# Moving the weight-scale passes of three ternary weight preparations into an earlier stage of a state-space and feed-forward block

### What is the reference?

```python
def _weight_quant(w):                       # one scale for the whole matrix
    scale = 1.0 / jnp.clip(jnp.mean(jnp.abs(w)), 1e-05)
    return jnp.clip(jnp.round(w * scale), -1.0, 1.0) / scale
def _bitlinear(x, w):
    return jnp.einsum('bsi,oi->bso', _act_quant(x), _weight_quant(w))

def attn(x):                                # x: 8 x 2048 x 1024
    delta = softplus(einsum('btd,ed->bte', x, Wd) + bd)
    # per feature, 16 states: state = exp(-delta*a)*state + delta*b*x ; y = sum of states
    return einsum('btd,ed->bte', y, Wo) + bo
def ffn(x):                                 # w_gate, w_up: 4096 x 1024, w_down: 1024 x 4096
    return _bitlinear(silu(_bitlinear(x, w_gate)) * _bitlinear(x, w_up), w_down)

x = x + layernorm(attn(layernorm(x)))
x = x + layernorm(ffn(layernorm(x)))
```

### Which lines change?

The preparation of a ternary weight is split into two generators, `prep_t_pass1` (absolute sum and scale) and `prep_t_pass2` (rounding, transposing, storing), each with its own load buffer. The pass 1 of all three weights now runs in stage A: two steps are emitted ahead of every `ec` block, and a loop at the stage's end would emit any that remain. The loops behind stage A run pass 2 alone. The barrier at the start of each preparation is gone; in its place the clearing of the sum waits for ACT's last instruction.

```diff
-        def prep_ternary_gen(d_wsrc, d_wT, O, I, wsc_col, name, es_w):
+        def prep_t_pass1(d_wsrc, d_wT, O, I, wsc_col, name, es_w):
+            RC, CC, IC, wv4_slice = _prep_geom(d_wsrc, O, I)
             RING = 4 if CC == 1 else 2
-            wbuf = Sx(f"{name}_buf", [128, RING, 2, 1024], F32)
+            wbuf = Sx(f"{name}_b1", [128, RING, 2, 1024], F32)
             acc = Sx(f"{name}_acc", [128, 2], F32)
+            dum = Sx(f"{name}_dum", [128, 2048], BF16)
-            sch.barrier()
             sch.add("gpsimd", lambda h: h.memset(acc[:, 0:1], 0.0),
-                    waits=[sch.chain("gpsimd")])
+                    waits=[ST("scalar"), sch.chain("gpsimd")])
...
                 sch.add("scalar",
                         lambda h, p=par: h.activation(
-                            out=tern[:].rearrange("p a b -> p (a b)")[:, 0:2048],
+                            out=dum[:],
                             in_=wbuf[:, p, :, :].rearrange("p a b -> p (a b)"),
                             func=AF.Abs, accum_out=acc[:, 1:2]),
...
             yield
+
+        def prep_t_pass2(d_wsrc, d_wT, O, I, wsc_col, name, es_w):
+            wbuf = Sx(f"{name}_b2", [128, RING, 2, 1024], F32)
+            tern = Sx(f"{name}_tern", [128, 2, I], BF16)
+            stage = Sx(f"{name}_stage", [128, IC, 256], BF16)
...
-        prep_step = make_prep_driver([(d_wg, d_tgT, DI, D, 0, "wg"),
+        prep_p1 = make_prep_driver(prep_t_pass1,
+                                   [(d_wg, d_tgT, DI, D, 0, "wg"),
+                                    (d_wu, d_tuT, DI, D, 2, "wu"),
+                                    (d_wdn, d_tdT, D, DI, 4, "wdn")])
+        prep_step = make_prep_driver(prep_t_pass2,
+                                     [(d_wg, d_tgT, DI, D, 0, "wg"),
                                       (d_wu, d_tuT, DI, D, 2, "wu")])
-        prep_step2 = make_prep_driver([(d_wdn, d_tdT, D, DI, 4, "wdn")])
+        prep_step2 = make_prep_driver(prep_t_pass2,
+                                      [(d_wdn, d_tdT, D, DI, 4, "wdn")])
...
                 for g in range(4):
                     for ec in range(KC):
                         if g >= 1 and ec % 3 == 0:
                             dcb = next(bq0, None)
                             if dcb is not None:
                                 emit_B_dc(0, dcb, w_extra=[t_ux0])
+                        prep_p1()
+                        prep_p1()
...
                 for dcb in bq0:
                     emit_B_dc(0, dcb, w_extra=[t_ux0])
+                while prep_p1():
+                    pass
```

More of the change, by code:

```diff
@@ L318, in emit_B_dc @@
                     inject()
[L321 to L433, removed]
-                            lnT_view[:, d_, g_ * QT:(g_ + 1) * QT],
-                            delta_view[:, d_, g_ * QT:(g_ + 1) * QT], ALU.mult),
-                            waits=([t_mmw] if d == 0 else []) + [sch.chain("vector")])
-                    if g == 0:
-                        t_ux0 = ST("vector")
-                for dcb in bq0:
-                    emit_B_dc(0, dcb, w_extra=[t_ux0])
@@ L442, in build_nc, with _prep_geom @@
-        if stop_phase <= 2:
-            return _finish()
-        sch.pe_fence()
-        prep_square(d_wo, "wo", barrier=False,
-                    dma_waits=[ST("scalar"), ST("vector")],
-                    first_tr_waits=[ST("scalar")])
-        t_wo = ST("scalar")
-        def prep_ternary_gen(d_wsrc, d_wT, O, I, wsc_col, name, es_w):
+        def _prep_geom(d_wsrc, O, I):
             RC = O // 128
@@ L453, in prep_ternary_gen @@
             IC = I // 128
-            wv = d_wsrc.rearrange("(r p) (c i) -> p r c i", p=128, i=1024)
             _wv = d_wsrc.rearrange("(b p) (c i) -> p b c i", p=128, i=1024)
@@ L459, in prep_ternary_gen @@
                 wv4_slice = lambda q: _wv[:, q // 2, 2 * (q % 2):2 * (q % 2) + 2, :]
-            wTv = d_wT.rearrange("(ic p) o -> p ic o", p=128)
+            return RC, CC, IC, wv4_slice
+        def prep_t_pass1(d_wsrc, d_wT, O, I, wsc_col, name, es_w):
+            RC, CC, IC, wv4_slice = _prep_geom(d_wsrc, O, I)
             Sx = lambda n, sh, dt: es_w.enter_context(nc.sbuf_tensor(n, sh, dt))
             RING = 4 if CC == 1 else 2
-            wbuf = Sx(f"{name}_buf", [128, RING, 2, 1024], F32)
+            wbuf = Sx(f"{name}_b1", [128, RING, 2, 1024], F32)
             acc = Sx(f"{name}_acc", [128, 2], F32)
-            tern = Sx(f"{name}_tern", [128, 2, I], BF16)
-            stage = Sx(f"{name}_stage", [128, IC, 256], BF16)
+            dum = Sx(f"{name}_dum", [128, 2048], BF16)
             sc2 = Sx(f"{name}_sc2", [1, 2], F32)
-            sch.barrier()
             sch.add("gpsimd", lambda h: h.memset(acc[:, 0:1], 0.0),
-                    waits=[sch.chain("gpsimd")])
+                    waits=[ST("scalar"), sch.chain("gpsimd")])
             t_abs = {}
@@ L516, in prep_ternary_gen @@
             yield
+        def prep_t_pass2(d_wsrc, d_wT, O, I, wsc_col, name, es_w):
+            RC, CC, IC, wv4_slice = _prep_geom(d_wsrc, O, I)
+            wTv = d_wT.rearrange("(ic p) o -> p ic o", p=128)
+            Sx = lambda n, sh, dt: es_w.enter_context(nc.sbuf_tensor(n, sh, dt))
+            RING = 4 if CC == 1 else 2
+            wbuf = Sx(f"{name}_b2", [128, RING, 2, 1024], F32)
+            tern = Sx(f"{name}_tern", [128, 2, I], BF16)
+            stage = Sx(f"{name}_stage", [128, IC, 256], BF16)
             swcol = s_wsc[:, wsc_col + 1:wsc_col + 2]
@@ L605, in prep_ternary_gen, with make_prep_driver @@
             sch.pe_fence()
-        def make_prep_driver(queue):
+        def make_prep_driver(genfn, queue):
             import contextlib
@@ L617, in step @@
                         state["stack"] = contextlib.ExitStack()
-                        state["gen"] = prep_ternary_gen(*args, state["stack"])
+                        state["gen"] = genfn(*args, state["stack"])
                     try:
@@ new lines, in build_nc, with emit_lnstats @@
+        prep_step2 = make_prep_driver(prep_t_pass2,
+                                      [(d_wdn, d_tdT, D, DI, 4, "wdn")])
+        def emit_lnstats(src_ap, dummy, waits=()):
+            sch.add("scalar", lambda h: h.activation(out=dummy[:], in_=src_ap, func=AF.Identity,
+                                                     accum_out=s_stats[:, 0:1]), waits=list(waits))
+            sch.add("scalar", lambda h: h.activation(out=dummy[:], in_=src_ap, func=AF.Square,
+                                                     accum_out=s_stats[:, 1:2]),
+                    waits=[sch.chain("scalar")])
+            t_s = ST("scalar")
+            sch.add("vector", lambda h: h.tensor_scalar(s_stats[:, 2:3], s_stats[:, 0:1],
+                                                        1.0 / D, None, ALU.mult),
+                    waits=[t_s, sch.chain("vector")])
+            sch.add("vector", lambda h: h.scalar_tensor_tensor(s_stats[:, 3:4], s_stats[:, 0:1],
+                                                               s_stats[:, 2:3], s_stats[:, 1:2],
+                                                               ALU.mult, ALU.subtract),
+                    waits=[sch.chain("vector")])
+            sch.add("vector", lambda h: h.tensor_scalar(s_stats[:, 3:4], s_stats[:, 3:4],
+                                                        -1.0 / D, None, ALU.mult),
+                    waits=[sch.chain("vector")])
+            t_v = ST("vector")
+            sch.add("scalar", lambda h: h.activation(out=s_stats[:, 6:7], in_=s_stats[:, 3:4],
+                                                     func=AF.Ln, bias=s_eps_ap), waits=[t_v])
+            sch.add("scalar", lambda h: h.activation(out=s_stats[:, 4:5], in_=s_stats[:, 6:7],
+                                                     func=AF.Exp, scale=s_negh_ap),
+                    waits=[sch.chain("scalar")], inc=1)
+            t_r = ST("scalar")
+            sch.add("vector", lambda h: h.scalar_tensor_tensor(s_stats[:, 5:6], s_stats[:, 2:3],
+                                                               -1.0, s_stats[:, 4:5],
+                                                               ALU.mult, ALU.mult),
+                    waits=[t_r, sch.chain("vector")])
+            return ST("vector")
@@ new lines, in build_nc @@
+        with nc.sbuf_tensor("lnscA", [128, D], F32) as lnscA, \
+             nc.sbuf_tensor("lnbfA", [128, D], BF16) as lnbfA, \
+             nc.sbuf_tensor("spA0", [128, 512], F32) as spA0, \
+             nc.sbuf_tensor("spA1", [128, 512], F32) as spA1:
+            with nc.psum_tensor("ptA", [128, KC, 1024], BF16) as ptA:
+                for tc in range(NC):
+                    x0c = s_x1[:, tc, :]
+                    t_st = emit_lnstats(x0c, lnscA, waits=[t_x0] if tc == 0 else ())
+                    sch.add("scalar",
+                            lambda h, src=x0c: h.activation(out=lnbfA[:], in_=src, func=AF.Identity,
```

(90 more changed lines are left out.)

### What does the profiler show before the change?

How to read it: one execution, slowest core, us unless ns; L and a number is a source line. 1 busy time by engine, 2 the same in 40 slices (tenths; PEclk the granted TensorE clock), 3 DMA queues, 4 the chain that set the end, 5 groups by cost and what they waited for, 6 DMA issues and landing times.

```text
span 4142.0 us, 25572 instructions; the slowest of 8 cores (4118.3 to 4142.0 us)
## 1 busy us (share of the span) xinstructions
PE 1300.1 (31%) x5260; PEld 529.3 (13%) x5260; DVE 1498.2 (36%) x2016; ACT 1449.5 (35%) x2106; POOL 265.9 (6%) x443
## 2 busy tenths in 40 slices
PE   1122110001110112022743621742621655517463
PEld 0100000000000001000311200311200222103221
DVE  0067756891000001000166982256982141021400
ACT  2644433334444443466223333223343211132201
POOL 0012211230000000000010220000000000000000
PEclk9965555555555555555875655875655876659766
DMA  4000010103225220423410101220101221103111
GB/s 65 0 0 1 0 20 31 61 31 106 95 87 187 93 94 29 172 92 122 132 61 8 54 11 41 84 69 6 51 15 41 82 71 36 46 31 102 51 41 51
DMA packets 164347, 245.36 MB, mean 59 GB/s; under 512 B 6113, under 2 KB 121058, under 8 KB 160098
## 3 DMA queue, kind: packets, MB, share of 16 engines
q1 hardware_dynamic: 159906, 235.07, 17.2%
q0 software_dynamic: 4288, 8.65, 1.4%
HBM read 218.80 MB, written 33.55 MB: 61 GB/s over the span
## 4 chain that ended last, share of the span: by engine, by line
DVE 26%; ACT 22%; PE 21%; DMA 14%; issue 9%; POOL 5%; ACTq 1%; DVEq 1%; SPq 0%; POOLq 0%
DVE s_sig L289 11%; PE pG L847 5%; PE pU L855 5%; POOL s_state L263 5%; PE pD L971 5%; DVE s_sig L296 4%; DMA wu_buf<-wu 4%; DMA wg_buf<-wg 3%; DVE s_ytmp L313 3%; DMA s_td<-tdT 2%; DMA wdn_buf<-wdn 2%; ACT s_h L937 2%; PE ptD L930 2%; PE pW L662 2%; DVE s_qs L879 2%
## 5 line engine op out<-in xcount | busy, mean ns | idle before, releaser
L282 ACT ACTIVATE s_abar<-s_dyq,s_nega 128x512 f32<-128x512 bf16 x512 | 369.4, 722 | 613.0 <-DVE s_sig L289 465.9
L289 DVE TENSOR_TENSOR_SCAN s_sig<-s_abar,s_state,s_lnf 128x512 bf16<-128x512 f32 x384 | 493.0, 1284 | 112.6 <-ACT s_abar L282 68.0
L971 PE MATMUL pD<-s_td,s_h 128*128 128x512 bf16 x1024 | 386.8, 561 | 217.6 <-DMA s_td<-tdT 214.1
L847 PE MATMUL pG<-s_tg,s_dyq 128*128 128x512 bf16 x1024 | 399.3, 390 | 135.5 <-DVE s_h L874 115.5
L855 PE MATMUL pU<-s_tu,s_dyq 128*128 128x512 bf16 x1024 | 399.2, 390 | 0.0
L313 DVE SCALAR_TENSOR_TENSOR s_ytmp<-s_sig,s_bprm,s_ytmp 128x512 bf16<-128x512 bf16 x448 | 336.5, 751 | 48.9 <-DVE s_sig L289 2.3
L263 POOL TENSOR_TENSOR s_state<-s_sig,s_onesp 128x1 bf16<-128x1 bf16 x384 | 247.6, 645 | 1274.0 <-DVE s_sig L296 446.9
L874 DVE TENSOR_TENSOR s_h<-s_gtmp,pU 128x512 bf16<-128x512 bf16 x128 | 88.1, 688 | 653.9 <-ACT s_gtmp L867 653.9
L867 ACT ACTIVATE s_gtmp<-pG,s_r1g 128x512 bf16<-128x512 f32 x128 | 87.9, 687 | 421.1 <-PE pU L855 251.3
L971 PEld LDWEIGHTS pD<-s_td,s_h 128*128 128x128 bf16 x1024 | 133.0, 134 | 470.6 <-issue 453.8
L662 PE MATMUL pW<-s_w,s_dyq 128*128 128x512 bf16 x256 | 90.4, 531 | 325.1 <-DVE s_x L682 199.0
(11 more groups left out here) (156 smaller groups left out, 1735.9 us busy)
## 6 DMA issues: line engine op xcount, KB each, us to landing
wg_buf<-wg SPq DMA_DIRECT2D x32, 1024.0 KB, 6.2
wu_buf<-wu SPq DMA_DIRECT2D x32, 1024.0 KB, 6.6
wdn_buf<-wdn SPq DMA_DIRECT2D x32, 1024.0 KB, 5.8
s_tg<-tgT SPq DMA_DIRECT2D x64, 512.0 KB, 3.6
s_tu<-tuT SPq DMA_DIRECT2D x64, 512.0 KB, 5.1
s_td<-tdT SPq DMA_DIRECT2D x64, 512.0 KB, 3.6
tgT<-wg_stage SPq DMA_DIRECT2D x16, 512.0 KB, 3.5
tuT<-wu_stage SPq DMA_DIRECT2D x16, 512.0 KB, 3.5
```

Source lines behind the costliest of these rows:

```text
L282: lambda h, d=dc, n_=n, p=pa: h.activation(out=s_abar[:, p, :], in_=delta_view[:, d, t0:t0 + QT], func=AF.Exp, scale=s_nega[:, d, n_:n_ + 1]),
L289: lambda h, d=dc, c_=col, p=pa, s=ps: h.tensor_tensor_scan(s_sig[:, s, :], s_abar[:, p, :], lnT_view[:, d, t0:t0 + QT], s_state[:, c_:c_ + 1],
L847: h.matmul(pGs[c_][:], q1T_view[:, k, t_ * 128:(t_ + 1) * 128], s_tg[:, wp, k4_, :], start=(k == 0), stop=(k == KC - 1)),
L971: lambda h, c_=c, k=kc, p=par, s_=sub, f=hf: h.matmul(pDs[c_][:, f * 512:(f + 1) * 512], q2T_view[:, c_, k, :], s_td[:, p, s_, f * 512:(f ...
```

### How fast was the old version?

| | before |
|---|---|
| time, median of 3 | 4139.92 us (4138.95 to 4151.55) |
| the profiled execution | 4143.58 us, span 4142.0 us |
| ACT busy in the span | 1449.5 us (35%) |
| DVE busy in the span | 1498.2 us (36%) |
| PE busy in the span | 1300.1 us (31%) |
| scan L289 on DVE, mean of one | 1284 ns |
| multiply-add L313 on DVE, mean of one | 751 ns |

### What did the forecast say?

ACT was taken as the chain in stage A outside the scan blocks, without gaps for sums. Removing 192 us from later stages and adding about 182 us left 10 us gain: 4130 us, range 4092 to 4166 us.

### What happened to the run time?

New time over old: 0.9898, so faster.

| | before | after |
|---|---|---|
| time, median of 8 each | 4143.09 us (4138.95 to 4151.55) | 4102.74 us (4092.43 to 4108.95) |
| ratio | | 0.9898, 95% interval 0.9885 to 0.9911 |
| the profiled execution | 4143.58 us, span 4142.0 us | 4104.84 us, span 4103.0 us |

The account below looks back on a forecast made before the run.

Parts of the forecast that it names:

- What stage A would grow by: Stage A, where ACT is the chain: about 64 us added for wg, 62 for wu, 42 for wdn, 14 for scales; about 182.
- four exposed loads: Stage A, group g = 0: loads emitted against ACT's latest instruction stand exposed, three of 5 us, one of 13; same for wu.
- three scale steps: Stage A: the scale steps of the three weights hold PE and ACT for some 14 us between them.
- What the later stages would lose: Behind stage A: pass 1 removed, all on the path; 50 us for wg, 72 for wu, about 70 for wdn, sum 192.
- The forecast of 10 us: Whole kernel: 192 us removed against about 182 us added leave 10 us as gain, giving 4130 us.
- what slips behind the scan blocks: Preparation of wg: 41 us of pass 1 go, and some 9 us of pass 2 slip behind the eight scan blocks: 50.
- The way to the other side: Stage A: sums behind scan blocks hide nothing, every load waits its full time; 210 us added, about 4158 us; slower 0.25.
- bad case: Stage A: sums waiting for POOL's state saves hide nothing, loads wait their full time; 210 us added, about 4158 us.

### Why was the prediction right in its direction and range, and short in its size?

**The main cause.** By its ratio of 0.9898 the change gains some 42 us (40 us between the two medians), and the gain has two parts. About 23 us come from running pass 1 between the blocks of stage A, where part of it lies beside other work: with the stage tile put back to its old offset, the change still had a ratio of 0.9944 to the kernel before, and with pass 1 in a row at the end of stage A, nothing beside it, the changed kernel's ratio was 1.0009. About 19 us come from a side effect of the diff: the tile that pass 2 stores from moved from 32 bytes behind a 256-byte boundary onto one. The packets of each 512 KB store then took 1.7 to 1.8 instead of 2.1 to 2.2 us, and the first packet of the 1 MB load queued behind it started 0.44 us earlier; whole loads fell from 6.2 to 5.5 us (`wg`) and from 6.3 to 5.7 us (`wu`) on the slowest core, the rest of it by their own transfer. The two parts come from ratios on different chips, each uncertain by some 6 to 8 us, hence "about".

**What stage A would grow by: right.** The prediction added 182 us: four exposed loads for `wg` and for `wu`, two for `wdn`, sixteen sums each, some under scan ends, and three scale steps. Stage A grew by 177.8 us. The mechanism was right too: outside the scan blocks ACT is the chain there, a softplus block with two sums took 8.3 us instead of 3.7, and in the first group, without scans, nothing was hidden but part of the waits for loads. That group, with all sums of `wg`, grew by 60.0 us where 64 was forecast (the 28 us of loads and 38 of sums that the forecast names add up to 66).

**What the later stages would lose: too small, and this is the term that failed.** The prediction took away 192 us: 50 for `wg`, 72 for `wu`, 70 for `wdn`. For `wu` pass 1 and `wdn` that was measured (72.0 and 70.5 us). For `wg` it was 69.9 us. Of the 20 missing there, 10.5 are the shorter loads: from the second load of pass 2 to its last store 255.6 us went by before and 245.1 after, and 258.0 with the tile put back at 32 bytes. Another 3.8 are the barrier: the first load of `wu` was issued 4.3 us after that last store before, when it waited for the store to land, and 0.5 us after it in the changed kernel. The last 5.6 are the start of pass 2: from its first load to its second 285.6 us went by with eight scan blocks between them, as little as the prediction had put down for the scan blocks alone. `wu` pass 2, for which no gain was forecast, gave 6.4 us, again by shorter loads.

**Where it was lucky.** The forecast of 10 us came from two sums that nearly cancel, so an error of a few per cent in either would have turned its sign. Without the tile the gain would have been about 23 us, the same direction and still in the range; that the measured 4102.74 us also fell within it is owed to the width of the range, as the sum held nothing of the 19 us.

**Why it was missed.** The prediction put down no change for pass 2 beyond what slips behind the scan blocks. The diff also took an 8-byte tile out of the allocation ahead of the tile that is stored, and that wasn't looked at. The Trainium skill, in "DMA: Bandwidth & Descriptors", section "How a descriptor splits into AXI transactions", says that a descriptor that does not start on a 256-byte boundary has a first transaction that starts at the boundary below it, and that the bytes ahead of its start still cost beats of 32 bytes. The runs agree in direction: the packets of a 512 KB store took 1.7 to 1.8 us from the boundary and 2.1 to 2.2 us at 32 and at 128 bytes behind it. By that section's count of beats, 128 bytes should cost clearly more than 32 (an estimate from the page for a piece of 512 bytes: 20 beats against 17, and 16 on the boundary); the two kernels differ neither in these packets nor in their ratios (0.9945 and 0.9944). So the beats don't fit. The number of transactions by the same count (three in both, two on the boundary; an estimate from the page) has the right order, but it would be half more where the packets took a quarter more; what is paid for is not shown.

**The way to the other side.** The prediction's bad case was that sums behind scan blocks hide nothing and 210 us are added. That is nearly what pass 1 in a row did: stage A grew by 213.8 us and the gain was gone. Interleaved, the waits of the sums for loads were 63.8 us instead of 112, and ACT's wait for DVE ahead of the softplus blocks 11.1 us instead of 71.1; of these 60 us, 13.7 went over to the sums. The condition of the bad case did show, as a smaller cost: the sums of `wu` and `wdn` waited 27.3 us for POOL's state saves. The loss didn't come because the wait ahead of the softplus blocks was there to be filled.

**What stays open.** Behind the store, a load's own transfer still took from 3.5 to 4.4 us (medians of single cores), longest for `wu` with pass 1 in a row and shortest for `wg` in the changed kernel, whatever the tile's place; this is why whole loads range from 5.5 to 6.3 us with the tile on the boundary. How the cores fall on one another may set it; it wasn't tried. As every tile on the boundary began on a multiple of 512 bytes too, no run shows that 256 is enough.

### What carries over to other kernels?

When work moves to a stage with slack, add up what it costs there in the engine's own order: about 100 us of sums (48 of 2.1 us) moved here. Spread over the blocks of the earlier stage they lengthened it by 178 us, less than the later stages saved; in a row at its end they lengthened it by 214 us, and nothing was gained. Read a diff for its allocations too: a small tile put ahead of a large one shifts every tile behind it. Put small tiles last, or pad, so that tiles that transfers read from begin on a 256-byte boundary (here multiples of 512 bytes), and look at the packets: the kernel before gained 0.29% by this alone.

### What did the runs show of the hardware?

A store from SBUF in pieces of 512 bytes is slower when the tile begins 32 or 128 bytes behind a 256-byte boundary of its partition than when it begins on one (a multiple of 512 bytes in these kernels): the packets of 512 KB took 2.14 to 2.19 us against 1.69 to 1.80, and 2 MB landed after 9.5 to 9.9 us against 8.3 to 8.8 (means over the eight cores). The 32 bytes cost as much as the 128. The first packet of a 1 MB load queued right behind such a 512 KB store started 2.36 to 2.40 us after the load's issue instead of 1.94 to 1.96, although the store's own landing hardly changes (3.5 to 3.6 us against 3.4 to 3.6). The cost falls on what is queued behind, so it is found in the load's row and not in the store's.
